# A decoder layer on one core: self- and cross-attention laid side by side in shared periods, cross-attention one batch behind

### What does this kernel compute?

```python
def _L0_attn_ref(x, W_qkv, W_out, b_out):            # 16 heads of 64, scale = 256 ** -0.5
    qkv = jnp.einsum('bnd,ed->bne', x, W_qkv)
    q, k, v = (to_heads(t) for t in jnp.split(qkv, 3, axis=-1))
    dots = jnp.einsum('bhid,bhjd->bhij', q, k) * scale
    topk_vals, _ = jax.lax.top_k(dots, 51)
    dots = jnp.where(dots >= topk_vals[..., -1:], dots, mask_value)
    attn = jax.nn.softmax(dots, axis=-1)
    out = jnp.einsum('bhij,bhjd->bhid', attn, jax.nn.relu(v))
    return jnp.einsum('bne,de->bnd', merge_heads(out), W_out) + b_out

def _L0_xattn_ref(x, context, w_q, w_k, w_v, w_o, b_o):   # 16 heads of 64
    q, k, v = heads(x @ w_q), heads(context @ w_k), heads(context @ w_v)
    attn = jax.nn.softmax(jnp.einsum('bhid,bhjd->bhij', q, k) * 64 ** -0.5, axis=-1)
    return merge_heads(jnp.einsum('bhij,bhjd->bhid', attn, v)) @ w_o + b_o

# _L0_ffn_ref: 8 experts of width 256, all computed for all tokens, the two best weighted per token
x = _layernorm(x + _L0_attn_ref(x, ...))
x = _layernorm(x + _L0_xattn_ref(x, ctx_768, ...))
x = _layernorm(x + _L0_ffn_ref(x, ...))
```

### Which lines change?

The loops over stages become one row of periods, from -1 to 104, written out without a loop. In period p the group p of self-attention has its scores computed, and group p - 25 of cross-attention has its whole turn; 25 is one batch of 16 groups and a lag of 9. So the periods 0 to 24 start no cross-attention, 25 to 63 start a group of each, and 64 to 88 start cross-attention alone. Both streams have their own projections, head tiles and weights in SBUF, and share two PSUM banks of scores, two of transposes, and two (`bank_a`, `bank_b`) for projections, spread inverses and out-projection. The projections of self-attention come in odd periods, those of cross-attention in even ones. The out-projection is done for one token tile a period, with the add and the statistics of its norm, and the bias is added to the residual by GpSimd beforehand. Queries and keys have one buffer where there were two. In self-attention the exponentials are written into the tile that the mask then overwrites. The result of the second norm goes to DRAM and comes back, for all batches, before the router; its transposes are made there.

The diff, cut to its core:

```diff
+    GROUPS = 2 * PAIRS
+    NG = B * GROUPS
+    NS = B * PAIRS
+    LAG = 9
+    OUT_RING = PAIRS + 2
+    SHIFT = GROUPS + LAG
+    LAST = NG + SHIFT
...
+        def self_group(p, lag):
+            return p - lag if 0 <= p - lag < NG else None
+        def cross_group(p, lag=0):
+            return p - SHIFT - lag if 0 <= p - SHIFT - lag < NG else None
+        def self_pair(p):
+            return (p + 1) // 2 if p % 2 == 1 and 0 <= (p + 1) // 2 < NS else None
+        def cross_pair(p):
+            c = p - SHIFT
+            return (c + 1) // 2 if c % 2 == 1 and 0 <= (c + 1) // 2 < NS else None
+        def spread_self(p):
+            return (p - 5) // 2 if p % 2 == 1 and 0 <= (p - 5) // 2 < NS else None
+        def spread_cross(p):
+            c = p - SHIFT
+            return c // 2 - 1 if c % 2 == 0 and 0 <= c // 2 - 1 < NS else None
+        def out_tile(p):
+            j, b = p % GROUPS, p // GROUPS
+            if 4 <= j < 4 + NT and 0 <= b - 1 < B:
+                return "self", b - 1, j - 4
+            if LAG + 1 <= j < LAG + 1 + NT and 0 <= b - 2 < B:
+                return "cross", b - 2, j - LAG - 1
+            return None
...
+        def turning(p):
+            b = (p - 4 - NT) // GROUPS - 1
+            return b if (p - 4 - NT) % GROUPS == 0 and 0 <= b < B else None
...
+                    if kind == "cross":
+                        sp.wait_ge(x2_ready, NT * (b + 1))
+                        sp.dma_start(x2_rows[b], y_sb[:]).then_inc(x2_stored, 16)
...
             load_experts(0)
+            for b in range(B):
+                sp.wait_ge(x2_stored, 16 * (b + 1))
+                sp.dma_start(moe[:, b * NT:(b + 1) * NT, :], x2_rows[b]).then_inc(moe_loaded[b], 16)
...
+                after(pe, ss_copied, GT * g + 2 * half)
+                after(pe, px_ready, upto(4 * c + 2 * half, 4 * NG))
+                scores(qs_high, qs_low, ks_high, ks_low, 2 * (g % 2) + half, ss_ready)
+            def cross_scores(p, half):
+                c = cross_group(p)
+                if c is None:
+                    return
+                if half == 0 and c % 2 == 0:
+                    pe.wait_ge(qkx_ready, c + 2)
+                pe.wait_ge(ss_copied, upto(GT * p + 2 + 2 * half, GT * NG))
+                after(pe, px_ready, 4 * c + 2 * half)
+                scores(qx_high, qx_low, kx_high, kx_low, 2 * (c % 2) + half, sx_ready)
...
+            for p in range(-1, LAST + GROUPS):
+                c = p - SHIFT
+                old, weigh = self_group(p, 3), self_group(p, 4)
+                if old is not None:
+                    pe.wait_ge(ok_ready, old + 1)
...
                     nc.tensor.matmul(ok_ps, ones_col[:], row_ok[:], start=True, stop=True).then_inc(ok_summed, 1)
+                self_scores(p, 0)
+                turn_cross(p, 2 * c - 1)
+                if weigh is not None:
...
+                    weigh_values(os_ps, vs_sb[:, weigh // 2 % 3], ps_T, weigh % 2).then_inc(pvs_done, 1)
+                n = spread_self(p)
+                if n is not None:
...
+                    spread_inverse(bank_b, invs[:, n % 2]).then_inc(invs_spread, 1)
+                n = spread_cross(p)
+                if n is not None:
...
+                    spread_inverse(bank_a, invx[:, n % 2]).then_inc(invx_spread, 1)
+                cross_scores(p, 0)
+                turn_self(p, 0)
+                m, k = self_pair(p), cross_pair(p)
+                if m is not None:
...
+                    project(bank_a, ws_pair, 0, x_T[:, 0, :], x_T[:, 1, :], P).then_inc(qs_proj, 1)
+                if k is not None:
...
+                    project_v(wx_pair, ctx_T0, ctx_T1, CTX1).then_inc(vx_proj, 1)
+                prev = cross_group(p, 1)
+                if prev is not None:
...
+                    weigh_values(ox_ps, vx_sb[:, prev // 2 % 2], px_T, prev % 2).then_inc(pvx_done, 1)
+                tile = out_tile(p)
+                if tile is not None:
+                    kind, b, i = tile
...
+                    for q in range(PAIRS):
+                        last = nc.tensor.matmul(bank_b[:, 0:D], o_T[:, (PAIRS * b + q) % OUT_RING, i * P:(i + 1) * P], wo[:, q, :], start=(q == 0), stop=(q == PAIRS - 1))
+                    last.then_inc(out_ready, 1)
+                self_scores(p, 1)
+                turn_cross(p, 2 * c)
+                b = turning(p)
+                if b is not None:
...
+                    for q in range(DC):
+                        for i in range(NT):
+                            last = nc.tensor.transpose(pt[q][:, i * P:(i + 1) * P], x1[:, i, q * P:(q + 1) * P], ident[:])
+                    last.then_inc(nt_ready, 1)
...
+                if m is not None:
...
+                    project(bank_b, ws_pair, 1, x_T[:, 0, :], x_T[:, 1, :], P).then_inc(ks_proj, 1)
+                if k is not None:
...
+                    project(bank_b, wx_pair, 1, ctx_T0[:], ctx_T1[:], CTX1).then_inc(kx_proj, 1)
+                cross_scores(p, 1)
+                turn_self(p, 1)
+                if m is not None:
+                    pe.wait_ge(qks_ready, 2 * m + 1)
...
+                    project_v(ws_pair, x_T[:, 0], x_T[:, 1], P).then_inc(vs_proj, 1)
+                if k is not None:
...
+                    project(bank_a, wx_pair, 0, x1_T[:, 0, :], x1_T[:, 1, :], P).then_inc(qx_proj, 1)
...
+            for p in range(-1, LAST + GROUPS):
+                c = p - SHIFT
+                new, cut, old, soon = self_group(p, 0), self_group(p, 1), self_group(p, 3), self_group(p, 2)
+                m, k = self_pair(p), cross_pair(p)
+                crossing, before = cross_group(p), cross_group(p, 1)
+                if new is not None:
+                    copy_scores(new, 0)
+                    copy_scores(new, 1)
+                if before is not None:
+                    copy_turned_cross(2 * before + 1)
+                n = self_pair(p - 1)
+                if n is not None:
...
+                    nc.scalar.activation(vs_sb[:, n % 3].rearrange("p c d -> p (c d)"), bank_a[:], ACT.Relu).then_inc(vs_copied, 1)
+                if cut is not None:
+                    count(cut, 0, 0)
+                    count(cut, 0, 1)
+                n = spread_self(p)
+                if n is not None:
...
+                    nc.scalar.copy(invs_wide[:], bank_b[:]).then_inc(invs_copied, 1)
+                n = spread_cross(p)
+                if n is not None:
...
+                    nc.scalar.copy(invx_wide[:], bank_a[:]).then_inc(invx_copied, 1)
+                if cut is not None:
+                    count(cut, 0, 2)
+                    count(cut, 0, 3)
+                if crossing is not None:
+                    exp_cross(2 * crossing, 0)
+                    exp_cross(2 * crossing, 1)
+                if old is not None:
+                    exp_self(old, 2)
+                    exp_self(old, 3)
+                    copy_turned_self(old, 0)
+                    copy_turned_self(old, 1)
+                if k is not None:
...
+                    nc.scalar.copy(vx_sb[:, k % 2].rearrange("p c d -> p (c d)"), bank_a[:]).then_inc(vx_copied, 1)
+                if new is not None:
+                    copy_scores(new, 2)
+                    copy_scores(new, 3)
+                if m is not None:
...
+                    nc.scalar.copy(qs_high[:], bank_a[:]).then_inc(qs_high_ready, 1)
+                if cut is not None:
                     for i in range(GT):
+                        count(cut, 1, i)
+                if crossing is not None:
+                    copy_turned_cross(2 * crossing)
+                b = turning(p)
+                if b is not None:
...
+                    for q in range(DC):
+                        nc.scalar.copy(x1_T[:, q, :], pt[q][:]).then_inc(nt_copied, 1)
+                if m is not None:
...
+                    nc.scalar.mul(ks_high[:], bank_b[:], SCALE["self"]).then_inc(ks_high_ready, 1)
+                if cut is not None:
+                    count(cut, 2, 0)
+                    count(cut, 2, 1)
+                if crossing is not None:
+                    exp_cross(2 * crossing + 1, 0)
+                    exp_cross(2 * crossing + 1, 1)
+                if old is not None:
+                    copy_turned_self(old, 2)
+                    copy_turned_self(old, 3)
+                if cut is not None:
+                    count(cut, 2, 2)
+                    count(cut, 2, 3)
+                if k is not None:
...
+                    nc.scalar.mul(kx_high[:], bank_b[:], SCALE["cross"]).then_inc(kx_high_ready, 1)
...
+                    nc.scalar.copy(qx_high[:], bank_a[:]).then_inc(qx_high_ready, 1)
+                if soon is not None:
+                    exp_self(soon, 0)
+                    exp_self(soon, 1)
...
+            for p in range(-1, LAST + GROUPS):
+                c = p - SHIFT
+                new, low, old = self_group(p, 0), self_group(p, 2), self_group(p, 3)
+                m, k = self_pair(p), cross_pair(p)
```

(98 more changed lines are left out.)

1045 lines of the change are left out of this document (447 added, 598 removed).

### What did one profiled run look like?

How to read it: one execution, slowest core, us unless ns; L and a number is a source line. 1 busy time by engine, 2 the same in 40 slices (tenths; PEclk the granted TensorE clock), 3 DMA queues, 4 the chain that set the end, 5 groups by cost and what they waited for, 6 DMA issues and landing times.

```text
span 2603.2 us, 40041 instructions
## 1 busy us (share of the span) xinstructions
PE 1938.9 (74%) x10528; PEld 1274.2 (49%) x10528; DVE 1678.1 (64%) x4091; ACT 1506.9 (58%) x3874; POOL 217.5 (8%) x984
## 2 busy tenths in 40 slices
PE   5666579975675699856666899666665998889986
PEld 2333355543343455533334455433433555677775
DVE  5888844448898444378897344498984443556656
ACT  7888724457888244478886344588881442233332
POOL 1111100001111000011111000111110000000000
PEclk7677789997677899977677899777677999799998
DMA  2000000000000000000000000000000010000000
GB/s 80 8 13 13 8 7 25 29 19 13 8 13 14 2 19 19 27 21 14 7 14 8 14 19 33 15 14 13 7 14 1 22 40 1 1 24 5 19 24 32
DMA packets 18431, 44.16 MB, mean 17 GB/s; under 512 B 1778, under 2 KB 5876, under 8 KB 17908
## 3 DMA queue, kind: packets, MB, share of 16 engines
q1 hardware_dynamic: 18164, 41.44, 4.8%
HBM read 39.33 MB, written 2.10 MB: 16 GB/s over the span
## 4 chain that ended last, share of the span: by engine, by line
issue 36%; PE 34%; DVE 15%; ACT 11%; DVEq 2%; POOL 1%; ACTq 1%; POOLq 0%; DMA 0%; SPq 0%
PE pt L458 6%; PE sc L452 6%; PE o_ps L466 4%; DVE p_sb L972 3%; DVE below L924 3%; PE pt L492 2%; PE proj L441 2%; ACT th_hid L727 2%; PE proj L442 2%; DVE next L935 2%; ACT side L732 2%; PE proj L429 2%; DVE top L916 2%; PE proj L422 2%; PE spare L466 2%
## 5 line engine op out<-in xcount | busy, mean ns | idle before, releaser
L458 PE MATMUL pt<-ident,p_sb 128*128 128x128 f32 x2048 | 350.7, 323 | 231.2 <-DVE p_sb L972 186.1
L458 PEld LDWEIGHTS pt<-ident,p_sb 128*128 128x128 f32 x2048 | 270.5, 164 | 316.0 <-issue 174.4
L727 ACT ACTIVATE th_hid<-s_sb,neg_cut 128x512 bf16<-128x512 f32 x512 | 363.4, 724 | 0.4 <-POOL neg_cut L370 0.3
L1019 DVE TENSOR_REDUCE neg_max<-sc 128x1 f32<-128x512 f32 x256 | 164.4, 684 | 211.4 <-PE sc L452 211.4
L466 PE MATMUL o_ps<-p_T,v_sb 128*64 128x256 f32 x1536 | 283.9, 526 | 3.3 <-ACT p_T L746 3.3
L719 ACT ACTIVATE s_sb<-sc 128x512 f32<-128x512 f32 x256 | 149.0, 586 | 199.1 <-PE sc L452 199.1
L972 DVE SCALAR_TENSOR_TENSOR p_sb<-s_sb,found,e_sb 128x512 f32<-128x512 f32 x256 | 181.5, 749 | 117.1 <-ACT e_sb L741 96.5
L452 PE MATMUL sc<-k_high,q_low 64*128 64x512 f32 x512 | 171.2, 573 | 105.0 <-DVE k_low L896 50.5
L806 ACT ACTIVATE p_sb<-sc,neg_max 128x512 f32<-128x512 f32 x256 | 174.2, 686 | 126.7 <-DVE neg_max L1019 126.7
L746 ACT COPY p_T<-pt 128x512 f32<-128x512 f32 x256 | 138.2, 596 | 112.3 <-PE pt L458 112.3
L916 DVE MAX8 top<-s_sb 128x8 f32<-128x512 f32 x256 | 164.0, 683 | 43.4 <-ACT s_sb L719 43.4
(11 more groups left out here) (163 smaller groups left out, 3939.9 us busy)
## 6 DMA issues: line engine op xcount, KB each, us to landing
w_pair<-w_self SPq DMA_DIRECT2D x32, 384.0 KB, 3.0
w_pair<-w_cross SPq DMA_DIRECT2D x32, 384.0 KB, 2.9
s_sb<-w_gate_up SPq DMA_DIRECT2D x8, 512.0 KB, 4.4
x_T<-xT SPq DMA_DIRECT2D x4, 512.0 KB, 3.5
x<-x SPq DMA_DIRECT2D x4, 512.0 KB, 3.4
s_sb<-w_down SPq DMA_DIRECT2D x8, 256.0 KB, 5.1
out<-moe SPq DMA_DIRECT2D x4, 512.0 KB, 3.4
ctx_T<-ctxT SPq DMA_DIRECT2D x4, 256.0 KB, 3.8
```

Source lines behind the costliest of these rows:

```text
L458: last = nc.tensor.transpose(bank[:, c * P:(c + 1) * P], probs_tile[:, c * P:(c + 1) * P], ident[:])
L727: ins = nc.scalar.activation(side_unused[:, i, :], s_sb[:, jj, i, :], ACT.Sign, bias=neg_cut[:, jj, c, i:i + 1], scale=1.0, accum_out=side ...
```

### What were the times without the change?

| | before |
|---|---|
| time, median of 3 runs | 2605.53 us (2603.09 to 2606.21) |
| the profiled execution: its time / its span | 2605.03 us / 2603.2 us |
| TensorE (PE) busy, instructions | 1938.9 us (74%), 10528 |
| VectorE (DVE) busy | 1678.1 us (64%), 4091 |
| ScalarE (ACT) busy | 1506.9 us (58%), 3874 |
| GpSimd (POOL) busy | 217.5 us (8%), 984 |
| mean granted TensorE clock | 0.834 |

### What happened to the run time?

| | before | after |
|---|---|---|
| time, median of 4 runs | 2604.31 us (2602.96 to 2606.21) | 2407.05 us (2396.36 to 2408.73) |
| profiled execution: time / span | 2605.03 / 2603.2 us | 2396.36 / 2394.6 us |
| PE / DVE / ACT busy | 1938.9 / 1678.1 / 1506.9 us | 1828.5 / 1687.7 / 1501.8 us |
| mean granted TensorE clock | 0.834 | 0.878 |

A forecast was written before the change was run, and what follows sets the result against it. The prediction took VectorE and ScalarE to bound self-attention, TensorE cross-attention. It summed 491 us of self-attention alone, 975 shared, 325 of cross-attention alone, about 80 to the experts and 369 of experts to 2240 us, range 2165 to 2345.

The forecast's parts named there:

- the work in a shared period: In each period holding both stages: VectorE works 22 us with the norm, ScalarE 21, TensorE 22 with the out-projection.
- 25 us for a shared period: 39 periods holding both stages take 25 us each, against 29.3 for the two apart: 975 us.
- cross-attention alone: Last 25 periods, only one stream there, with waits for exponentials not hidden: 13 us each, 325 us.
- self-attention alone: 25 periods and the start, before both stages run together: 26 x 18.9 = 491 us.
- the ends: About 80 us from the last cross group to the experts, against some 50 before; then 369 us of experts.
- The way to the other side: In shared periods TensorE stays at 0.71 clock and a period takes 34 us: about 2620 us; slower given 0.03.

### Why was the prediction right in direction and wrong in size?

**The main cause of the gain.** The kernel became 7.6% faster because self- and cross-attention run side by side in 39 periods. One group of each took 34.1 us in the kernel before (546.2 us a batch of 16) and takes 27.8 us in a shared period; over 39 periods that is 248 us. In the 25 periods at either end, where each stream runs alone, they take 34.8 us together, the start and the draining of self-attention included, so these give nothing and cost 16 us; another 22 us are lost between the last cross group and the experts. That leaves the 209 us by which the profiled spans differ (197 us in the medians). The run that shows it: with 16 shared periods fewer, cross-attention two batches behind instead of one, all else as it was, the kernel took 2533.8 us instead of 2407.05. The Trainium skill (Perfetto Trace Analysis, Optimization Strategy) says that interleaving stretches with different most-contended engines may help; here it does, with the numbers just given.

By subtraction, 4.8 of the 6.3 us gained per shared period are the transitions between the stages, which come no more, and 1.5 are true overlap of steady work, since the steady rates of before were 18.9 us a group of self-attention and 10.4 of cross-attention, 29.3 together. No run took the two apart.

**Right, in part by luck: the work in a shared period.** Some 22 us for each of VectorE and TensorE and 21 for ScalarE were forecast; the trace has 22.3, 22.0 and 21.1. For TensorE the forecast counted the full clock, and took for self-attention the 9.8 us of cross-attention. Its 22.0 us were measured at a granted clock of 0.90, which is some 20 us at the full one (an estimate, 22.0 x 0.90): less work than forecast, at a lower clock.

**Wrong: 25 us for a shared period.** It took 27.8, which makes 1083.6 us of the 39 instead of 975: 109 of the 155 us by which the profiled span (2394.6 us) lies over 2240. The step that failed is the sizing of the shared period by each engine's total work, 22 us, in which the out-projection was counted as work of TensorE that fits beside the others', with 3 us added for hand-overs. A period without an out-projection tile took 25.8 us, nearly as forecast; one with a tile took 29.3, and there are 16, and the eight next to them took some 28.4. So 56 of the 109 us come with the tiles' own periods, 21 with the eight, and 32 from 25.8 instead of 25 in all 39.

What the traces and runs show in its place is a chain that goes round once a period: TensorE in its fixed order up to the second scores of self-attention and the transposes of the first cross tile, VectorE's copy of that tile and all it does behind it, the next scores. The tile of 3.7 us stands inside TensorE's part of it. With seven eighths of the tile's products left out, 3.2 us, the periods with a tile fell from 29.3 to 27.3 us and the kernel took 2342.99 us: so TensorE's products are 2 of the 3.5 us that come with a tile, and the cause of the other 1.5 stays open. That the place in the order counts, and not VectorE's total, is shown by about one microsecond of VectorE taken from each shared period at either of two places. In the maxima of the first cross tile it made the 39 periods 10.2 us shorter, in those of the second, ahead of the next exponentials and scores, 23.4 us. It is not a clean ring: even the second place gave back 23.4 of 34.8 us. The whole kernels took 2401.54 and 2367.96 us, but most of that difference lies in cross-attention alone, where the clock differed, and not in the shared periods.

**Wrong: cross-attention alone.** 325 us were forecast, 25 periods of 13, and 371.7 measured. Three quarters of the excess are a term that the forecast had at nothing: in the first two of these periods self-attention's last groups still drain, and the two took 60.4 us for 26. One of them holds a search for an exact value over some 10 us of VectorE, which the kernel before makes too. The other 23 periods took 13.5 us each.

**Right in the sum by luck: self-attention alone.** 491 us were forecast up to the first shared period and 498.2 measured. The rate was wrong, 20.0 us a period for 18.9, which is 25 us over 22 periods, and the start with the first three periods took 57.5 us where four periods at the old rate, 75.6 us, were counted. Nothing was changed in the arithmetic of self-attention, but it has one buffer of queries and keys where there were two, and tiles of the out-projection in its periods. With the tiles' products cut the rate was 19.8; what the buffers cost was not tried.

**Right: the ends.** 80 us were forecast between the last cross group and the experts and 71.8 measured (1953.5 to 2025.3 us), 369 us of experts and 369.3 measured. The terms add up: 108.6 + 46.7 + 7.2 - 8.2 + 0.3 = 154.6 us.

**The way to the other side.** It was that the clock stays at 0.71 in the shared periods, which would have made 2620 us. It rose instead, to 0.90, with TensorE busy for 79% of them, where it had been busy for 65% of self-attention before.

### What carries over to other kernels?

When two stages with different limits are laid over each other, count what the old order spent between the stages, batch by batch, before the overlap of their steady rates: here it was three quarters of the gain. Count the draining and filling at the two ends as well, since it does not vanish there: two such periods took 60 us. Then size the shared period by the chain through the engines' fixed orders, not by the busiest engine, and price each new piece of work by whether it stands ahead of a hand-over on that chain. The longest wait on the page is no guide to it. With self-attention's second scores put ahead of the out-projection tile, ScalarE's waits for scores fell from 97.8 to 40.9 us in all and the kernel took 2411.44 us for 2407.05. With the small product that waits for GpSimd put later in TensorE's order, 92.3 us of waits came back as others and the kernel took 2434.84 us. And compare two kernels stage by stage, with the clock of each stage: a stage that the edit hardly touches can differ by 20 us.

### What did the runs show of the hardware?

The clock of TensorE has two levels, 1.2 and 2.4 GHz, granted 0.50 and 1.00 in the windows below, and the same work falls now on the one and now on the other. Two periods of cross-attention alone, with the same 68 products of TensorE and no wait to speak of, in one execution (the kernel whose first maxima read 64 columns):

```profile
1850.27:1862.92 12.65, 12.37 (x68) 7.42 (x68) 3.62 (x7) 4.64 (x12) 0.00 (x0) 1.00 0.08 22
1872.90:1890.11 17.21, 16.93 (x68) 9.93 (x68) 3.63 (x8) 4.65 (x12) 0.00 (x0) 0.70 0.05 16
```

The lower level costs this period 4.6 us. Ahead of both TensorE had waited the same 1.59 us for ScalarE, so the wait alone does not tell which it will be. In the kernel after, the periods 80, 82, 84 and 86 all took 12.7 us; in this one 82, 84 and 86 took 17.2, and so they did with the out-projection cut. Over the last 23 periods such differences make 311.2 us at 0.95, 333.0 at 0.88, and 331.4 at 0.89 in the kernel with the later count, whose edit reaches only the first of them. That is as much as many an edit is worth.

In the shared periods, two with the same number of instructions of TensorE (146) took 26.54 us at a granted clock of 0.94 and 28.18 us at 0.88, VectorE being busy 22.28 and 22.29 us in them. There the clock fell after TensorE had waited at the border of two periods: for 3.12 and 0.90 us ahead of the first window here, for 1.57 and 0.68 ahead of the second; between the two the full clock was granted.

```profile
1236.20:1239.40 3.20, 3.20 (x16) 2.07 (x14) 1.15 (x5) 3.20 (x9) 1.03 (x5) 0.50 0.01 3
1263.50:1270.20 6.70, 5.19 (x26) 3.69 (x26) 4.12 (x12) 6.56 (x17) 0.61 (x3) 0.50 0.00 1
```

The second time it stayed low into self-attention's weighing of values, sixteen products, which took 3.54 us instead of 2.21; at the full clock as many products of cross-attention's weighing took 1.95 us.

```profile
1238.95 2.21 PE L494 MATMUL os_ps<-ps_T,vs_sb 128*64 128x256 f32 x16
```

```profile
1266.96 3.54 PE L494 MATMUL os_ps<-ps_T,vs_sb 128*64 128x256 f32 x16 [1.51 <-DVE rows_ok L957]
```

So a wait can be paid twice, once as itself and once in what comes behind it. This agrees with the Trainium skill (TensorE: Matmul & The Clock Gate, What's actually happening), by which the gate passes half of the clock's pulses until the array has been busy. It also takes back part of a saving: with the out-projection cut, the clock was 0.89 for 0.95 in cross-attention alone, and of 26 us of products left out there only 7 showed in the time.
